# Two layers of attention and feed-forward: the bias of late score tiles moves from TensorE to VectorE, and a layer-norm tail is deferred

## What was changed

1. The score tiles with p < 3 of the second half of round 2 and of the whole of round 3 (18 of 64) get no bias matmuls. VectorE adds the bias instead, from PSUM into the `prob` buffer, and ScalarE takes the exponential there in place. The bias for this, turned round in memory, goes out from the linear attention's part as a second half of the table (one copy on VectorE, one store), and four DMAs ("late_bias") fetch it into the parts of `bias_k_hi` and `bias_k_lo` that are no longer read.
2. The tail of FF0, chunk 1, moves from times -0.6 to -0.2 of the attention's list to 0.03 to 0.24, and its first half (normalize, residual) from GpSimd to VectorE. The projections, the gate, and the turn that depend on it move back with it; those of turns 0 to 3 move a little.
3. The score tiles of a round are made in another order: heads 0 and 1 of two banks, then heads 2 and 3. "Place" is split into the spread on GpSimd, which is now a step of its own, placed earlier, and the rest; the first tops wait for two early projections, not four, which have other banks.
4. In both feed-forward stages the steps 2 to 4 of the tails come one or two steps of the list later.

```diff
         missing, bias_row = place("missing", 4 * K, TAB, parts=H1), place("bias_row", 5 * K, TAB, parts=H1)
+        bias_back = place("bias_back", 5 * K + 512, TAB, parts=H1)
         wk_hi, wk_lo = place("wk_hi", 8 * K, H0 * DK, dt=F32R), place("wk_lo", 9 * K, H0 * DK, dt=F32R)
...
         bias_hi_ready, bias_ready = sem("bias_hi_ready"), sem("bias_ready")
+        bias_back_ready, bias_late_in, biased = sem("bias_back_ready"), sem("bias_late_in"), sem("biased")
         wa_w_scaled, wa_w_hi, wa_w_ready, bq_scaled = (sem(s) for s in ("wa_w_scaled", "wa_w_hi", "wa_w_ready", "bq_scaled"))
...
         TAIL = 5
-        POOL_TAILS = ((FF0, 1), (WA, 0))
+        POOL_Z = ((WA, 0),)
+        POOL_XN = ((FF0, 1), (WA, 0))
 
...
                     center(dve, c)
-            elif k == 2 and (stage, c) not in POOL_TAILS:
+            elif k == 2 and (stage, c) not in POOL_Z:
 
...
             elif k == 3:
-                if (stage, c) not in POOL_TAILS and (stage, c) not in FAST_TAILS:
+                if (stage, c) not in POOL_Z and (stage, c) not in FAST_TAILS:
                     dve.wait_ge(dve_own.sem, dve_own.count)
...
                     moments(dve, x, c)
-            elif k == 4 and stage != FF1 and (stage, c) not in POOL_TAILS:
+            elif k == 4 and stage != FF1 and (stage, c) not in POOL_XN:
                 apply_x(dve, c)
...
                 roots(pool, c)
-            if (stage, c) in POOL_TAILS and k in (0, 3):
+            if (stage, c) in (POOL_Z if k == 0 else POOL_XN) and k in (0, 3):
                 pool.wait_ge(rstd_ready, len(rooted))
...
                     nc.scalar.copy(wvg_hi[:, :], wvg_raw[:, :]).then_inc(wa_w_hi, 1)
-            act.wait_ge(table_out, 16)
+            act.wait_ge(table_out, 2 * 16)
             slot = 0
...
             turn_dve(dve, LA, 1)
+            dve.wait_ge(bias_row_ready, 1)
+            nc.vector.tensor_copy(bias_back, backwards(bias_row)).then_inc(bias_back_ready, 1)
             dve.wait_ge(wq_hi_ready, 1)
...
                 timed.append((time, len(timed), step))
-            for c, g, time in ((0, 2, -0.72), (0, 3, -0.5), (1, 0, 0.05), (1, 1, 0.3), (1, 2, 0.95), (1, 3, 1.2)):
+            for c, g, time in ((0, 2, -0.5), (0, 3, 0.0), (1, 0, 0.46), (1, 1, 0.66), (1, 2, 1.0), (1, 3, 1.2)):
                 at(time, "cat", c, KEY, g)
-                at(time + 0.1, "cat", c, QUERY, g)
+                at(time + 0.08, "cat", c, QUERY, g)
             for c, time in ((0, -0.4), (1, 1.3)):
...
             at(-0.35, "gate", 0)
-            at(-0.02, "gate", 1)
+            at(0.85, "gate", 1)
             for k in range(TAIL):
-                at((-0.6, -0.45, -0.4, -0.3, -0.2)[k], "tail", FF0, 1, k)
-            at(-0.1, "turn", WA, 1)
+                at((0.03, 0.05, 0.13, 0.19, 0.24)[k], "tail", FF0, 1, k)
+            at(0.38, "turn", WA, 1)
             for n in range(len(TURNS)):
                 r, begin = n // 2, 0.44 * n - 1.02
-                at(max(begin - 0.3, -1.1 + 0.01 * n), "part", QUERY, n)
-                at(max(r - 0.96, -0.9) + 0.01 * n, "part", KEY, n)
+                at(max(begin - 0.3, -1.1 + 0.01 * n, 0.56 if n == 4 else -2), "part", QUERY, n)
+                at(max(r - 0.96, -0.7) + 0.01 * n, "part", KEY, n)
                 for u in range(QBANKS):
...
                 at(begin + 0.41, "negate", n)
-                at(begin + 0.52 if n else -0.31, "place", n)
-                at(begin + 0.6 if n else -0.22, "settle", n)
+                at(begin + 0.42, "spread", n)
+                at(0.1 if n == 1 else begin + 0.52, "place", n)
+                at(0.115 if n == 1 else begin + 0.6, "settle", n)
             for n in range(len(ROUNDS)):
-                for k, (u, p) in enumerate((u, p) for u in range(U) for p in range(4)):
+                for k, (u, p) in enumerate((u + b, 2 * h + p) for u in range(0, U, 2) for h in range(2) for b in range(2) for p in range(2)):
                     at(n + k / 16, "prob", n, u, p)
...
                 at(n + 1.4, "back", n)
+            at(2.07, "late_bias")
             at(2.5, "flat_turn", 0)
-            at(2.6, "project_out", 0)
+            at(2.7, "project_out", 0)
             for k in range(TAIL):
-                at(2.7 + 0.12 * k, "tail", WA, 0, k)
-            at(3.4, "turn", FF1, 0)
+                at((2.72, 2.75, 2.78, 3.2, 3.25)[k], "tail", WA, 0, k)
+            at(3.65, "turn", FF1, 0)
             timed.sort()
...
         order = [("turn", FF0, 0), ("tail", LA, 1, 0)] + feed_forward(0, {
-            (UP, 0, 3): [("tail", LA, 1, 1)], (HIDDEN, 0, 1, 0): [("tail", LA, 1, 2)], (HIDDEN, 0, 1, 1): [("tail", LA, 1, 3)],
-            (HIDDEN, 0, 1, 2): [("tail", LA, 1, 4)], (HIDDEN, 0, 2, 2): [("turn", FF0, 1)],
-            (UP, 1, 3): [("tail", FF0, 0, 0)], (HIDDEN, 1, 1, 0): [("tail", FF0, 0, 2)], (HIDDEN, 1, 1, 1): [("tail", FF0, 0, 3)],
-            (HIDDEN, 1, 1, 2): [("tail", FF0, 0, 4)], (HIDDEN, 1, 1, 3): [("clear", 0)], (HIDDEN, 1, 2, 1): [("turn", WA, 0)],
+            (UP, 0, 3): [("tail", LA, 1, 1)], (HIDDEN, 0, 1, 1): [("tail", LA, 1, 2)],
+            (HIDDEN, 0, 1, 3): [("tail", LA, 1, 3), ("tail", LA, 1, 4)], (HIDDEN, 0, 2, 2): [("turn", FF0, 1)],
+            (UP, 1, 3): [("tail", FF0, 0, 0)], (HIDDEN, 1, 1, 1): [("tail", FF0, 0, 2)],
+            (HIDDEN, 1, 1, 3): [("tail", FF0, 0, 3), ("tail", FF0, 0, 4), ("clear", 0)], (HIDDEN, 1, 2, 1): [("turn", WA, 0)],
             **{(HIDDEN, 1, 2, o + 2): [cat] for o, cat in enumerate(EARLY_CATS[:2])},
...
             (SUM, 0, 1, 1): [("project_out", 1)], (HIDDEN, 0, 1, 0): [("tail", WA, 1, 0)],
-            (HIDDEN, 0, 1, 1): [("tail", WA, 1, 2)], (HIDDEN, 0, 1, 2): [("tail", WA, 1, 3)], (HIDDEN, 0, 1, 3): [("tail", WA, 1, 4)],
+            (HIDDEN, 0, 1, 2): [("tail", WA, 1, 2)], (HIDDEN, 0, 1, 3): [("tail", WA, 1, 3), ("tail", WA, 1, 4)],
             (HIDDEN, 0, 2, 2): [("turn", FF1, 1)],
-            (UP, 1, 3): [("tail", FF1, 0, 0)], (HIDDEN, 1, 1, 0): [("tail", FF1, 0, 2)], (HIDDEN, 1, 1, 1): [("tail", FF1, 0, 3)]})
+            (UP, 1, 3): [("tail", FF1, 0, 0)], (HIDDEN, 1, 1, 1): [("tail", FF1, 0, 2)],
+            (HIDDEN, 1, 1, 3): [("tail", FF1, 0, 3)]})
         order += [("tail", FF1, 1, 0), ("tail", FF1, 1, 2)]
...
 
+        BIASED = [s for s in order if s[0] == "prob" and s[3] < 3 and (s[1] == 3 or s[1] == 2 and s[2] >= U // 2)]
+        BIASED_AT = {s: k for k, s in enumerate(BIASED)}
+
+        def late_bias(pair):
+
+            half = (bias_k_hi, bias_k_lo)[pair // 4]
+            flat_at = f32(half[:, 4 + pair % 4, :])
+            back = backwards(flat_at)
+            return bass.AP(back.tensor, back.offset, [list(back.ap[0]), [0, 2], list(back.ap[-1])])
+
         RING = [s for s in order if s[0] in ("prob", "cat", "v", "gate")]
...
 
-        EARLY_BANKS = (0, 2, 7, 0)
+        EARLY_BANKS = (0, 2, 5, 3)
 
...
             before = users[-1]
-            if before[0] == "prob":
+            if before in BIASED_AT:
+                pe.wait_ge(biased, BIASED_AT[before] + 1)
+            elif before[0] == "prob":
                 pe.wait_ge(prob_ready, PROB_AT[before] + 1)
...
                                  ).then_inc(k_apart_in[n % 4], 16)
+            elif what == "late_bias":
+
+                sp.wait_ge(probs_mm, 2 * 4 * U)
+                sp.wait_ge(table_out, 2 * 16)
+                for half, into in enumerate((bias_k_hi, bias_k_lo)):
+                    for k in range(2):
+                        sp.dma_start(f32(into[KB * k:KB * (k + 1), 4:7, :]),
+                                     bass.AP(table.tensor, H1 * TAB + P - KB + (8 * half + k) * TAB,
+                                             [[1, KB], [2 * TAB, 3], [1, KWIN]])).then_inc(bias_late_in, 16)
         def wa_pool(pool, step):
...
                     nc.gpsimd.memset(vhalf, 0.0).then_inc(v_fixed, 1)
-            elif step[0] == "place":
+            elif step[0] == "spread":
 
...
                 else:
-                    pe.wait_ge(cat_ready, len(EARLY_CATS))
+                    pe.wait_ge(cat_ready, 2)
                 for s in range(2):
...
                 both = o[:, 0:2 * wide].rearrange("p (a j) -> p a j", a=2)
-                for k, bias in enumerate((bias_k_hi, bias_k_lo)):
+                for k, bias in enumerate(() if step in BIASED_AT else (bias_k_hi, bias_k_lo)):
                     pe.matmul(both, turned[:, :], bias[:, pair:pair + 1, 0:wide].broadcast_to([P, 2, wide]), start=(k == 0),
...
                                    qcat[:, TURNS[n][1], c * CH + queries.start:c * CH + queries.stop],
-                                   start=False, stop=True, skip_group_check=True)
+                                   start=step in BIASED_AT, stop=True, skip_group_check=True)
                 mm.then_inc(probs_mm, 1)
...
                             mm = pe.matmul(ps[32 * p:32 * p + VCOLS, PV, queries], vhalf[:, j, 4 * gg + p, :],
```

(33 more changed lines are left out.)

## The computation

```python
x = x + layernorm(linear_attention(layernorm(x)))     # stage LA:  16 heads of 64
x = x + layernorm(ternary_ffn_0(layernorm(x)))        # stage FF0: 128 -> 512 -> 512 -> 512 -> 128
x = x + layernorm(window_attention(layernorm(x)))     # stage WA:  16 heads of 8
x = x + layernorm(ternary_ffn_1(layernorm(x)))        # stage FF1

# window_attention; N = 1024, offsets = 0..64 and 96, 128, 192 (some of them twice)
scores = einsum("bhnd,bhnod->bhno", q, k[:, :, n - offsets]) * 8 ** -0.5
scores = scores + pos_bias.T[None, :, None, :]        # one bias per head and distance
scores = where(n - offsets >= 0, scores, -inf)
out = softmax(scores) @ v[n - offsets]                # then a gate and a projection
# ffn
h = silu(x @ w1 * s1) * (x @ w2 * s2)
h = gelu(h @ h1 * t1); h = gelu(h @ h2 * t2); y = h @ w3 * s3
```

## Where the time went without the edit

| what | before |
|---|---|
| time, median of 3 runs (lowest to highest) | 355.68 us (353.4 to 356.68) |
| the profiled execution: its time, the span of its slowest core | 354.93 us, 353.1 us |
| PE busy (share of the span) | 295.4 us (84%) |
| VectorE, ScalarE, GpSimd busy | 193.8, 156.1, 85.8 us |
| the chain that ended last: PE, DVE, issue, POOL, ACT, DMA | 52%, 22%, 8%, 8%, 6%, 2% |
| exponentials of the score tiles, L1158, x64 | 35.7 us, 560 ns each |
| bias matmuls, L1079, both halves, x128 | 51.5 us |
| spread of the maxima on GpSimd, L1000, x8 | 15.3 us, 1908 ns each |
| PE from 155 to 292 us, waits for the spread | 6.4 us in 5 waits |

### One profiled run, no edit

The page is one execution under the profiler, slowest core; times in us unless marked ns, Lnnn a source line. Parts: engine busy times, 40 slices in busy tenths (PEclk is TensorE's granted clock), DMA queues, the critical chain, the costliest instruction groups (busy, mean ns, idle before and its releaser), DMA issues.

```text
span 353.1 us, 5257 instructions; the slowest of 8 cores (349.9 to 353.1 us)
## 1 busy us (share of the span) xinstructions
PE 295.4 (84%) x1928; PEld 237.4 (67%) x1928; DVE 193.8 (55%) x681; ACT 156.1 (44%) x248; POOL 85.8 (24%) x83
## 2 busy tenths in 40 slices
PE   0699999988399799797684989999879898969991
PEld 0289976688266477585673877888657766757881
DVE  0821011389878448656845668787651105575845
ACT  2255236600157267462310754533325547637860
POOL 1286500041411101340436022402137300020101
PEclk9999999999879789988665899999989999999996
DMA  7989800000000000004304012642940000000001
GB/s 168 232 199 244 205 3 2 1 2 0 2 0 0 1 2 0 0 1 91 60 1 89 0 33 52 123 68 42 183 119 2 0 2 2 0 0 2 1 30 31
DMA packets 40178, 17.58 MB, mean 50 GB/s; under 512 B 28788, under 2 KB 37080, under 8 KB 40152
## 3 DMA queue, kind: packets, MB, share of 16 engines
q1 hardware_dynamic: 35656, 10.08, 14.0%
q0 software_dynamic: 4208, 6.51, 7.9%
q10 hardware_dynamic: 288, 0.65, 0.9%
HBM read 12.09 MB, written 0.55 MB: 36 GB/s over the span
## 4 chain that ended last, share of the span: by engine, by line
PE 52%; DVE 22%; issue 8%; POOL 8%; ACT 6%; DMA 2%; POOLq 0%; DVEq 0%
PE ps L1079 6%; PE ps L1105 4%; PE ps L436 4%; PE ps L91 4%; PE ps L93 3%; PE ps L92 3%; PE ps L1086 3%; POOL rstd L278 3%; DVE stats L259 3%; DVE ps L1208 3%; POOL spread L1000 3%; PE ps L697 3%; PE ps L1054 3%; PE ps L698 2%; DMA x<-in_x 2%
## 5 line engine op out<-in xcount | busy, mean ns | idle before, releaser
L278 POOL TENSOR_TENSOR rstd<-rstd,minus_half 128x4 f32<-128x4 f32 x18 | 20.1, 1118 | 168.4 <-DVE rstd L265 168.4
L697 PE MATMUL ps<-hid_hi,h 128*128 128x512 f32 x128 | 54.0, 422 | 7.6 <-DVE hid_lo L784 7.4
L1158 ACT ACTIVATE prob<-ps 128x512 f32<-128x512 f32 (+2 forms) x64 | 35.7, 560 | 44.0 <-PE ps L1086 42.5
L698 PE MATMUL ps<-hid_lo,h 128*128 128x512 f32 x128 | 52.6, 411 | 0.0
L1208 DVE CUSTOM_DVE_ANT_0 ps<-ps,bias_q 128x224 f32<-128x224 f32 (+6 forms) x128 | 43.5, 396 | 11.3 <-PE ps L1054 11.0
L697 PEld LDWEIGHTS ps<-hid_hi,h 128*128 128x128 f32 x128 | 25.3, 197 | 17.1 <-DVE hid_lo L784 11.0
L759 ACT ACTIVATE hid_hi<-ps,ff_scale 128x512 fp32r<-128x512 f32 x32 | 22.4, 700 | 26.5 <-PE ps L698 26.5
L784 DVE TENSOR_TENSOR hid_lo<-gelu,hid_hi 128x512 fp32r<-128x512 f32 x32 | 22.0, 689 | 20.7 <-ACT gelu L763 20.6
L1054 PE MATMUL ps<-kcat,q_apart 128*128 128x224 f32 (+6 forms) x128 | 27.4, 314 | 5.3 <-DMA q_apart<-qcat 3.0
L1086 PEld LDWEIGHTS ps<-qcat,k_apart 128*128 128x128 f32 x152 | 26.9, 193 | 5.2
L1054 PEld LDWEIGHTS ps<-kcat,q_apart 128*128 128x128 f32 x128 | 22.9, 220 | 8.8 <-DMA q_apart<-qcat 5.6
(11 more groups left out here) (160 smaller groups left out, 649.1 us busy)
## 6 DMA issues: line engine op xcount, KB each, us to landing
h<-in_L_h1t POOLq DMA_DIRECT2D x2, 1024.0 KB, 13.1
h<-in_L_h2t POOLq DMA_DIRECT2D x2, 1024.0 KB, 13.4
q_apart<-qcat SPq DMA_DIRECT2D x32, 64.0 KB, 2.3
k_apart<-kcat SPq DMA_DIRECT2D x16, 88.0 KB, 2.8
bias_k_lo_raw<-bias_by_distance SPq DMA_DIRECT2D x2, 512.0 KB, 11.1
k_apart<-kcat SPq DMA_DIRECT2D x16, 64.0 KB, 2.0
wk_raw<-in_L_WK ACTq DMA_DIRECT2D x1, 512.0 KB, 7.0
x<-in_x SPq DMA_DIRECT2D x2, 256.0 KB, 8.3
```

What stands on the lines that cost most here:

```text
L278: nc.gpsimd.tensor_tensor(rstd[:, cols], rstd[:, cols], minus_half[:, :], ALU.pow).then_inc(rstd_ready, 1)
L697: pe.matmul(ps[:, bank, :], w[:, k, o * P:(o + 1) * P], hid_hi[i][src][:, k, :], start=(k == 0), stop=False)
L698: return pe.matmul(ps[:, bank, :], w[:, k, o * P:(o + 1) * P], hid_lo[i][src][:, k, :], start=False, stop=(k == NB - 1))
L1158: nc.scalar.activation(prob[:, k % SLOTS, cols], ps[:, ring_bank(step), cols], ACT.Exp).then_inc(prob_ready, 1)
```

## On the chip

Faster: a run takes 2.8% less time than it did.

The changed kernel takes 344.54 us (median of 4 runs, 344.19 to 345.02), the kernel before 355.74 us in the same comparison (353.4 to 356.68): the ratio is 0.9716, with a 95% interval of 0.969 to 0.9741. Ratios and their intervals here are of fast runs alone (in a slow run one half of the chip shows a lower clock), so they can differ by some tenths of a per cent from the quotient of the two medians.

The account below looks back on a forecast made before the run. The prediction took TensorE as the limit late in the window attention and a chain through GpSimd early in it. Its terms gave 355.7 - 6.5 - 2.5 - 1 = 345.7 us; it forecast 345.5 us, range 339.5 to 352.

Parts of the forecast that it names:

- 18 pairs of bias matmuls taken off TensorE: Late window attention: removing pairs of 0.49 us each saves at most 8.8 us; 6.5 us counted as gained.
- the deferred tail: Early window attention: moving GpSimd's 4.4 us out of the first round's way, with later second-chunk projections, gains 2.5 us.
- the later tail steps in the feed-forward stages: Feed-forward stages: an inverse root of 1.39 us in the chain is hidden some of the time, gaining 1 us.
- The addition itself: Late window attention: one VectorE addition of about 0.7 us per tile replaces the bias pair, delaying the last weighing 0.7 us.
- there is room for it: Late window attention: VectorE, busy 1.47 of 15 us in the last round, can take the additions of about 0.7 us.
- The way to a slower time: Window attention: late second-chunk maxima and queued additions lose some 12 us against 8 gained, giving 360 us; slower by over 1%: 0.04.

## Looking back

### Why the total was right and its parts were wrong

The forecast was 345.5 us (its terms add up to 345.7), in a range of 339.5 to 352; 344.5 us was measured. It was made of 6.5 us from 18 pairs of bias matmuls taken off TensorE, 2.5 us from the deferred tail and 1 us from the later tail steps in the feed-forward stages. The total held by luck: all three terms were off, and their errors cancelled.

**The main cause is the later tail steps in the feed-forward stages.** With this edit alone the kernel took 347.17 us, against 356.95 us before: a ratio of 0.9729 (0.9637 to 0.9821), where the whole change has 0.9716. With everything but this edit it took 357.54 us, a ratio of 0.9989 (0.9947 to 1.0032). The mechanism was named rightly: VectorE works in order, waits for an inverse root of 1.39 us on GpSimd, and behind it stands the remainder (`hid_lo`) that TensorE needs. The term was mis-sized, 1 us against 9.8 (6 to 13 by the interval); of these, 8.3 us are seen in the traces, 6.3 in the first feed-forward stage (FF0, cut at the attention's first projection) and 2.0 behind the last weighing. The waits could be read on the page before: 7.4 us of idle time for `hid_lo` in front of the hidden matmuls (0.3 us afterwards). I had priced the root as a single piece of the chain instead.

There is a second, smaller price, the clock. In the kernel before TensorE was busy 4.45 of 7 us in 112 to 119 us, waiting three times, 1.9 us at the longest, and its granted clock (of 1.2 and 2.4 GHz) was then 0.50 in 119 to 125 us on the slowest core and 0.72 on six others. With the steps moved it was 1.00. What it cost is shown by the kernel with everything but the moved steps. Its FF0 took 52.7 us on the two cores that had the waits and kept the clock, and 55.3 to 55.6 us on the six where it fell twice; in the kernel before, 54.0 to 54.3 us where it fell once. FF0 of the changed kernel took 47.7 us. So of the 6.4 us between 54.1 and 47.7, the medians, about 5.0 are waits and 1.4 the clock.

The Trainium skill ("TensorE: Matmul & The Clock Gate", section "HAM oscillation — how this bites in real kernels") describes a kernel that waits for data before each tile of work, and whose next tile then starts at the slow clock. By that rule a wait costs more than its own length. This case's trace agrees on seven of eight cores, with 0.50 or 0.72 right behind the waits and 1.00 without them, and here several waits of at most 1.9 us were enough; the eighth core kept 1.00 behind the same waits.

**The bias matmuls: the term that failed was 6.5 us of gain; about nothing was measured.** The work did go: 36 matmuls fewer, in pairs that took 0.49 us of the chain, at most 8.8 us. But with the bias put back on TensorE the kernel took 346.65 us, a ratio of 0.97 (0.964 to 0.976) against 0.9716, so a gain of some 2 us can't be excluded, but one of 6.5 can. The attention, from its first projection to the last weighing, takes 136.6 us (median of the cores) with the additions on VectorE and 136.0 with the bias on TensorE. In round 3, with 12 of the 18 tiles, 0.6 us was gained (18.6 against 19.2 us). Round 2, with the other six, takes 24.3 us on three cores, no less than with the bias on TensorE, and 25.8 to 26.1 us on the other five.

The gain was given back in two ways. TensorE now waits: on the slowest core, in 240 to 272 us, 3.6 us for the spread of the maxima against 2.7 with the bias on TensorE, 1.5 us for VectorE's additions and 0.6 us for the collected result, against none, and later 1.2 us for exponentials and 0.4 us for the normalized rows. And its clock falls to 0.50 behind the waits: on all eight cores behind a wait of 1.3 us for an addition, and on five of them also behind the wait of 2.1 to 2.4 us ahead of the last maxima; these are the five that take about 1.6 us longer in round 2. With the bias matmuls in place no core fell below 1.00 there. One weighing of 32 matmuls took 2.74 us of the chain behind such a fall, against 1.85 us at the full clock. Even where the clock held in round 2 nothing was gained, so the waits alone ate the gain there; in round 3, where the clock fell on every core, the two aren't told apart.

The addition itself was priced well (687 ns against 0.7 us). The step that failed is "there is room for it" on VectorE: room on average, but the moments of the tail that follows the attention (0.88 and 0.39 us) and its copy out of PSUM (0.70 us) stand ahead of additions in the same in-order list. No run moved these away, so that they alone cause the waits for additions is read from the chain and not shown.

**The deferred tail: 2.5 us forecast, nothing measured.** The first spread of maxima did lose the 4.4 us ahead of it. But the same tail's second half, 3.13 us on GpSimd, now stands ahead of the second spread, in the chain at 188.02 us, and the second chunk's projections come later. The kernel with the deferred tail, the new tile order and the later tail steps took 346.65 us; the one with the later steps alone took 347.17 us. Round 0 of the attention even ended about 2 us later with them (66.7 against 64.6 us behind the first projection, median of the cores), and rounds 2 and 3 took 1.4 and 1.0 us less. Which of these parts brought the loss and which the gain is open.

**The way to a slower time** that the prediction named was that the second chunk's maxima come late and the additions queue behind them, with 12 us lost. No such loss came: with all of it in, the attention took 136.6 us, against 136.9 before.

### What to carry to other kernels

Before pricing a change by the matmuls that it removes, read the idle time that the page shows in front of the costliest matmul groups, and who ended it: 7.4 us in front of the hidden matmuls was the largest thing to be had here, and a few moved entries in a list took it. Where an engine works in order, put more than one piece of what the bottleneck needs next ahead of an instruction that waits for a third engine; two were enough here. Work taken off TensorE bought almost nothing here, since TensorE then waited for the engine that took it over: check those waits, and the granted clock behind them, before counting the saved columns. And read all eight cores: those that kept the clock, beside those that lost it, give the price of the waits and of the clock apart.

### What the runs showed of the hardware that I had not expected

- Three waits of TensorE, 2.9 us in all and none over 1.9 us, within about 7 us were followed by 6 us at half clock (0.50, 1.2 GHz) on the slowest core. On six cores the clock was 0.72 in these 6 us, and one kept 1.00 with the same waits. The same program, with the same waits, can thus lose the clock on one core and not on another. In the first feed-forward stage a fall cost about 1.4 us, beside 5.0 us of waits.
- TensorE with more matmuls was as fast as with fewer: with 36 further bias matmuls it was busy 8.00 of 8 us at 1.00, without them 7.16 of 8 us at 0.80, and the whole kernel took 346.65 us against 344.54 us, in different comparisons (ratios 0.97 and 0.9716).
- The three other parts of the change gave 0.1% without the moved tail steps, and 0.1% with them (0.9729 to 0.9716), while two cores of one kernel can differ by 4 us in the attention alone (133.0 to 136.9 us among the cores of the changed kernel, the shorter ones by about 2 us up to the end of round 0 and by 1.6 us in round 2).
